# Attention stage: key-mask bias for four batches at a time, the two best experts found in the routing stage, and another order on TensorE and ScalarE

### What does this kernel compute?

```
scores = jnp.einsum('bhqd,bhkd->bhqk', q, k) / scale          # 16 heads of 8
scores = jnp.where(mask == 0, NEG, scores)                    # NEG = -1e9
attn = jax.nn.softmax(scores, axis=-1)
out = jnp.einsum('bhqk,bhkd->bhqd', attn, v)
...
gate_logits = xs @ Wg                                         # 8 experts
weights, sel = jax.lax.top_k(gate_logits, TOP_K)              # TOP_K = 2
weights = jax.nn.softmax(weights, axis=1)
...
x = x + jnp.tanh(g_xattn[0]) * _L0_xattn_ref(_layernorm(x), ctx, ctx, mask)
x = x + jnp.tanh(g_ffn[0]) * _L0_ffn_ref(_layernorm(x), ...)
```

### What does the change do?

Masks go into a buffer of two times four batches, on semaphores of their own. VectorE's `masks` stage converts four masks at once, finds the rows' maxima, scales them and forms the bias, one of these steps per turn at most (the last two share one). The factor that clears fully masked rows moves from VectorE to GpSimd, behind the power in `root1`. VectorE no longer takes the two best experts in the attention stage; the scores of all batches stay in a PSUM bank of their own, and the routing stage finds the two best with ten instructions over all batches and one that removes the best. On TensorE `turn_out` comes ahead of `turn_m`, and `pe_xnT` follows it; on ScalarE `act_xnT` comes ahead of the exponentials. Cut to its core:

```diff
+    cf[:, CF_D:CF_D + E] = E - np.arange(E)
...
-    mk = sb(keep, "mk", [P, 2, P], I32)
+    mk = sb(keep, "mk", [P, 2, 4, P], I32)
...
+    s_mk = [sem(keep, f"masks_in{k}") for k in range(2)]
...
-        q.dma_start(mk[:, i % 2, :], mask_d[i, 0]).then_inc(s_in[i % 2], 16)
+    def load_mask(q, i):
+        q.dma_start(mk[:, i // 4 % 2, i % 4, :], mask_d[i, 0]).then_inc(s_mk[i // 4 % 2], 16)
...
             pe.wait_ge(o["xn_ready"], i + 1)
-            wait(pe, o["score_read"], i)
+            if o["ps"] is not ps0:
+                wait(pe, o["score_read"], i)
             nc.tensor.transpose(o["ps"][:, 0:P], o["xn"][:, k % 2, :], ident).then_inc(o["xn_t"], 1)
...
             pe.wait_ge(o["xnT_ready"], i + 1)
-            nc.tensor.matmul(o["ps"][:, P:P + E], o["xnT"][:, k % 2, :], wr[l][:], start=True, stop=True).then_inc(o["score_mm"], 1)
+            to = o["ps"][:, P:P + E] if l else ps0[:, 256 + i * E:256 + (i + 1) * E]
+            nc.tensor.matmul(to, o["xnT"][:, k % 2, :], wr[l][:], start=True, stop=True).then_inc(o["score_mm"] if l else s_all, 1)
         return stage
...
-                 "av_done", "ao_ready", "out_t", "o_read", "o_step", "var2", "rstd2", "pool_step", "init_done", "x_step")
+                 "av_done", "ao_ready", "out_t", "o_read", "o_step", "var2", "rstd2", "pool_step", "init_done", "x_step", "pow_done")
...
+                def mask_load(i, k, h):
+                    wait(sp, s["mask_bits"], i // 4 - 1)
+                    if i > 1:
+                        load_mask(sp, i)
...
-                    wait(sp, s["mask_bits"], i - 1)
+                    wait(sp, s["var1"], i - 1)
...
                 def root1(i, k, h):
                     g.wait_ge(s["var1"], i + 1)
-                    g.tensor_tensor(rs[:, k, :], mv[:, k, 1:2], half[:], ALU.pow).then_inc(s["rstd1"], 1)
+                    wait(g, s["q_step"], 4 * i - 7)
+                    g.tensor_tensor(rsraw[:, k, :], mv[:, k, 1:2], half[:], ALU.pow).then_inc(s["pow_done"], 1)
+                    g.wait_ge(s["pow_done"], i + 1)
+                    g.wait_ge(s["row_any"], i // 4 + 1)
+                    g.tensor_tensor(rs[:, k, :], rsraw[:, k, :], anyk[:, i:i + 1], ALU.mult).then_inc(s["rstd1"], 1)
                 def root2(i, k, h):
...
                     wait(v, s["rstd1"], i - 1)
-                    wait(v, s_in[k], 48 * (h + 1))
+                    v.wait_ge(s_in[k], 32 * (h + 1))
                     ch = Chain(v, s["x_step"], i, 2)
...
                     v.tensor_scalar(mv[:, k, 1:2], mv[:, k, 1:2], LN_EPS, None, ALU.add).then_inc(s["var1"], 1)
-                    wait(v, s["mask_ready"], i - 1)
-                    v.tensor_scalar(nz[:, k, :], mk[:, k, :], 0.0, None, ALU.not_equal).then_inc(s["mask_bits"], 1)
+                def masks(i, k, h):
+                    g, four = i // 4, slice(i // 4 * 4, i // 4 * 4 + 4)
+                    if i % 4 == 0:
+                        v.wait_ge(s_mk[g % 2], 64 * (g // 2 + 1))
+                        wait(v, s["mask_ready"], g)
+                        v.tensor_scalar(nz[:], mk[:, g % 2], 0.0, None, ALU.not_equal).then_inc(s["mask_bits"], 1)
+                    elif i % 4 == 1:
+                        v.wait_ge(s["mask_bits"], g + 1)
+                        v.reduce_max(anyk[:, four], nz[:], AX.X).then_inc(s["row_any"], 1)
+                    elif i % 4 == 2:
+                        v.wait_ge(s["row_any"], g + 1)
+                        v.tensor_scalar(bigk[:, four], anyk[:, four], BIG, None, ALU.mult).then_inc(s["bias_step"], 1)
+                        yield
+                        v.wait_ge(s["bias_step"], g + 1)
+                        v.scalar_tensor_tensor(mb[:, four, :], nz[:], 1.0, bigk[:, four].unsqueeze(2).broadcast_to([P, 4, P]),
+                                               ALU.subtract, ALU.mult).then_inc(s["mask_ready"], 1)
                     yield
-                    v.wait_ge(s["mask_bits"], i + 1)
-                    v.reduce_max(anyk[:, k, 0:1], nz[:, k, :], AX.X).then_inc(s["row_any"], 1)
-                    yield
-                    v.wait_ge(s["row_any"], i + 1)
-                    ch = Chain(v, s["bias_step"], i, 1)
-                    yield from ch.step(v.tensor_scalar(anyk[:, k, 1:2], anyk[:, k, 0:1], BIG, None, ALU.mult))
-                    ch.end()
...
-                    v.tensor_scalar(mb[:, bass.ds(i, 1), :].rearrange("p a k -> p (a k)"), nz[:, k, :], 1.0, anyk[:, k, 1:2],
-                                    ALU.subtract, ALU.mult).then_inc(s["mask_ready"], 1)
-                    ch = Chain(v, s["q_step"], i, 5)
-                    yield from ch.step(v.tensor_tensor(rs[:, k, :], rs[:, k, :], anyk[:, k, 0:1], ALU.mult))
+                    ch = Chain(v, s["q_step"], i, 4)
                     yield from ch.step(v.tensor_scalar(qn[:], xs[:, bass.ds(i, 1), :].rearrange("p a d -> p (a d)"), mv[:, k, 0:1], rs[:, k, :],
...
-                skewed(B, [(0, lambda i, k, h: maxima(0, i, k)), [(4, norm1), (-6, dve_top(v, o))],
+                skewed(B, [(0, lambda i, k, h: maxima(0, i, k)), [(4, norm1), (6, masks)],
...
-                           (-1, lambda i, k, h: exps(0, i, k)), (-5, act_xnT(act, o)), (-1, lambda i, k, h: exps(1, i, k)),
+                           (-5, act_xnT(act, o)), (-1, lambda i, k, h: exps(0, i, k)), (-1, lambda i, k, h: exps(1, i, k)),
...
                 skewed(B, [(1, lambda i, k, h: turn(0, i, k)), (-6, pe_score(pe, o, 0)),
-                           (0, lambda i, k, h: first(0, i, k)), (-1, turn_m), (-3, turn_out), (1, lambda i, k, h: turn(1, i, k)),
-                           (-1, lambda i, k, h: second(0, i, k)), (0, lambda i, k, h: first(1, i, k)), (-5, pe_xnT(pe, o)),
+                           (0, lambda i, k, h: first(0, i, k)), (-3, turn_out), (-1, turn_m), (-5, pe_xnT(pe, o)),
+                           (1, lambda i, k, h: turn(1, i, k)),
+                           (-1, lambda i, k, h: second(0, i, k)), (0, lambda i, k, h: first(1, i, k)),
                            (-1, lambda i, k, h: second(1, i, k)), (-2, weigh)], slots=4)
...
                     eb = cf[:, CF_E:CF_E + E * B].rearrange("p (e t) -> p e t", e=E)
-                    ch(v.tensor_copy(topi[:], topi8[:, :, 0:2]))
-                    for k in range(2):
-                        ch(tt(oh[k][:], topi[:, :, k].unsqueeze(1).broadcast_to([P, E, B]), eb, ALU.is_equal))
+                    if l == 0:
+                        v.wait_ge(s_all, B)
+                        left = ps0[:, 256:512].rearrange("p (t e) -> p t e", e=E)
+                        down = cf[:, CF_D:CF_D + E].unsqueeze(1).broadcast_to([P, B, E])
+                        for k in range(2):
+                            best = oh[k][:].rearrange("p e t -> p t e")
+                            over = lambda x: x.unsqueeze(2).broadcast_to([P, B, E])
+                            ch(v.tensor_reduce(tops[:, k], left, AX.X, ALU.max))
+                            ch(tt(eq[:], left, over(tops[:, k]), ALU.is_equal))
+                            ch(tt(eq[:], eq[:], down, ALU.mult))
+                            ch(v.tensor_reduce(fst[:], eq[:], AX.X, ALU.max))
+                            ch(tt(best, down, over(fst[:]), ALU.is_equal))
+                            if k == 0:
+                                ch(v.scalar_tensor_tensor(rest[:], best, -3e38, left, ALU.mult, ALU.add))
+                                left = rest[:]
+                    else:
+                        ch(v.tensor_copy(topi[:], topi8[:, :, 0:2]))
+                        for k in range(2):
+                            ch(tt(oh[k][:], topi[:, :, k].unsqueeze(1).broadcast_to([P, E, B]), eb, ALU.is_equal))
                     tt(sel[:], oh[0][:], oh[1][:], ALU.add).then_inc(s_sel, 1)
...
-                        tt(wx[:], topv[:, :, 1], topv[:, :, 0], ALU.subtract).then_inc(s_wx, 1)
+                        tt(wx[:], tops[:, 1], tops[:, 0], ALU.subtract).then_inc(s_wx, 1)
                         v.wait_ge(s_we, 1)
```

More of the change, by code:

```diff
@@ L28 @@
 BIG = 1e9
-CF_ID, CF_UPI, CF_IOTA, CF_P, CF_E, CF_THR, CF_J, CF_U, CF_H, CF_W = 0, 128, 256, 384, 385, 641, 897, 897 + NT, 897 + 2 * NT, 901 + 2 * NT
+CF_ID, CF_UPI, CF_IOTA, CF_P, CF_E, CF_THR, CF_J, CF_U, CF_H, CF_D, CF_W = 0, 128, 256, 384, 385, 641, 897, 897 + NT, 897 + 2 * NT, 901 + 2 * NT, 909 + 2 * NT
 CB_ID, CB_UPS, CB_ONE, CB_TRI, CB_SEL, CB_T, CB_SELM, CB_W = 0, 128, 256, 384, 512, 544, 608, 616
@@ L192, in _ @@
                     load_tile(act, i)
+                    load_mask(act, i)
                 with nc.allow_non_contiguous_dma(reason="small weights, transposed on the way in"):
@@ L214, in _ @@
                 v.tensor_copy(bT[:], pb[:, 0:3 * E * FC])
+    st0 = ExitStack()
+    ps0 = ps(st0, "psR0")
+    s_all = sem(keep, "scores_done")
     def router_buffers(st, l):
@@ L221, in router_buffers @@
         o["xnT"] = sb(st, f"xnT{l}", [P, 2, P])
-        o["ps"] = ps(st, f"psR{l}")
+        o["ps"] = ps(st, f"psR{l}") if l else ps0
```

(15 more changed lines are left out.)

### What does the profiler show before the change?

The page is one execution under the profiler, slowest core; times in us unless marked ns, Lnnn a source line. Parts: engine busy times, 40 slices in busy tenths (PEclk is TensorE's granted clock), DMA queues, the critical chain, the costliest instruction groups (busy, mean ns, idle before and its releaser), DMA issues. The chain is left out here.

```text
span 1208.4 us, 29615 instructions
## 1 busy us (share of the span) xinstructions
PE 1004.3 (83%) x9865; PEld 814.7 (67%) x9865; DVE 789.9 (65%) x2896; ACT 537.3 (44%) x1509; POOL 574.5 (48%) x810
## 2 busy tenths in 40 slices
PE   2899999993777787758599996589999999999991
PEld 1465555552577776748344443389999999999991
DVE  4799999987465665668477877645555555554543
ACT  1566666662244443423366663134444444444440
POOL 2344444521277777668156664034444444444420
PEclk9899999996599999955599997589999999999996
DMA  6411111000011111122223331000000000000016
GB/s 173 101 35 38 37 37 37 24 13 10 14 51 51 51 49 51 45 73 75 70 65 110 105 92 53 0 23 26 26 26 25 26 26 26 26 25 26 26 20 215
DMA packets 66310, 60.35 MB, mean 50 GB/s; under 512 B 16848, under 2 KB 53936, under 8 KB 66160
## 3 DMA queue, kind: packets, MB, share of 16 engines
q1 hardware_dynamic: 48928, 39.40, 11.0%
q0 software_dynamic: 9088, 18.63, 5.3%
q10 hardware_dynamic: 8144, 0.42, 0.5%
HBM read 42.82 MB, written 15.60 MB: 48 GB/s over the span
## 5 line engine op out<-in xcount | busy, mean ns | idle before, releaser
L770 PE MATMUL pm_f<-in_f,w_f 128*128 128x128 f32 x3408 | 408.4, 277 | 1.0 <-DVE b_f L819 1.0
L792 ACT ACTIVATE in_f<-pm_f,b_f 128x128 f32<-128x128 f32 x852 | 242.8, 368 | 356.1 <-PE pm_f L770 356.1
L770 PEld LDWEIGHTS pm_f<-in_f,w_f 128*128 128x128 f32 x3408 | 395.3, 193 | 1.6 <-issue 1.6
L817 DVE COPY w_f<-wts 128x512 f32 (+1 forms) x355 | 212.9, 602 | 130.7 <-issue 85.1
L746 POOL DMA_INDIRECT results<-y_f,dst x142 | 144.5, 1017 | 227.8 <-DVE y_f L825 209.0
L742 POOL DMA_INDIRECT xg_f<-normed,src x142 | 171.4, 1207 | 124.1 <-SPq L737 72.4
L780 PE MATMUL pm_f<-w_f,in_f 128*128 128x128 f32 x1136 | 151.3, 276 | 0.6 <-ACT in_f L792 0.6
L780 PEld LDWEIGHTS pm_f<-w_f,in_f 128*128 128x128 f32 x1136 | 139.1, 193 | 1.3 <-ACT in_f L792 1.0
L825 DVE TENSOR_TENSOR y_f<-pm_f,b_f 128x128 f32<-128x128 f32 x142 | 40.5, 285 | 125.3 <-PE pm_f L780 124.1
L417 DVE TENSOR_REDUCE mx<-p 128x4 f32<-128x512 f32 x128 | 82.2, 683 | 8.0 <-PE p L512 7.1
L758 PE MATMUL pt_f<-cf,xg_f 128*128 128x128 f32 x142 | 43.2, 304 | 53.1 <-DMA xg_f<-normed,src 52.9
(11 more groups left out here) (235 smaller groups left out, 1758.8 us busy)
## 6 DMA issues: line engine op xcount, KB each, us to landing
wts<-in_L_ffn_W SPq DMA_DIRECT2D x56, 256.0 KB, 3.1
normed<-xn SPq DMA_DIRECT2D x64, 64.0 KB, 1.5
yg_b<-results SPq DMA_DIRECT2D x32, 128.0 KB, 2.0
wts<-results SPq DMA_DIRECT2D x8, 512.0 KB, 6.9
xg_f<-normed,src POOLq DMA_INDIRECT x142, 2.9
results<-y_f,dst POOLq DMA_INDIRECT x142, 2.3
wts<-in_L_ffn_W SPq DMA_DIRECT2D x1, 2048.0 KB, 8.6
out<-wts SPq DMA_DIRECT2D x4, 512.0 KB, 5.3
```

Of the source, the lines that this page charges most:

```text
L770: last = mm(to, wb[n][:, k, c * F + f * P:c * F + (f + 1) * P], act_in[n][:, k, c * P:(c + 1) * P], start=c == 0, stop=c == chunks - 1)
L792: last = nc.scalar.activation(act_in[n + 1][:, k, f * P:(f + 1) * P], pmm[n][k][:, f * P:(f + 1) * P], fn, bias=bb[n][:, k, f:f + 1])
L817: v.tensor_copy(wb[n][:, k, :], frm)
```

### How long did it take before?

| what | measured |
|---|---|
| time, median of 3 runs | 1212.25 us (1210.15 to 1212.66) |
| the profiled execution: its own time, its span | 1210.33 us, 1208.4 us |
| attention stage, 100 to 160 us of the span: PE, DVE, ACT, POOL busy | 56.28, 58.35, 40.99, 29.53 us of 60; granted TensorE clock 1.00 |
| one turn: from L530 at 150.10 us to L530 at 157.69 us | 7.59 us |
| small VectorE instructions of each batch there: L391, L401, L251, L254 (two), mean | 0.153, 0.146, 0.155, 0.066 and 0.165 us |
| routing stage, first VectorE instruction L641 | at 283.85 us |

### What was predicted before the run?

VectorE was taken to set the attention stage's pace before the change, TensorE after it. Shorter turns, longer routing and the attention tail summed as 1212.3 - 15 + 3.9 - 1 = 1200 us, range 1193 to 1208 us.

### Did it help?

The kernel now needs 1.0% more time.

The changed kernel took 1224.55 us (median of 4 runs, 1224.13 to 1224.94) beside 1212.28 us before: a ratio of 1.0105, 95% interval 1.0091 to 1.0118. It is 12.3 us slower. The profiled execution took 1224.18 us and spans 1222.2 us.

A forecast was written before the change was run, and what follows sets the result against it.

The forecast's parts named there:

- a turn of about 7.05 us: Attention stage: with TensorE then setting the pace, each turn would take about 7.05 us, 0.5 to 0.55 us less.
- the wait for the queries: Attention stage, TensorE: its wait for ScalarE's copy of the queries, 0.25 us a turn, would be filled by the output's turn.
- the wait for the maxima's copy: Attention stage, TensorE: the keys' turn must wait for the copy of the maxima, giving back part of the gain; not sized separately.
- its tail: End of the attention stage: no longer waiting for best-expert steps, it would give back about 1 us.
- The 28 turns: Attention stage: the saving per turn was counted over some 28 full turns, 15 us in all.
- The reason for ending slower: Attention stage: TensorE's new order waits on ScalarE, turn stays 7.59 us, longer routing shows, 1216 us; slower by over 0.2%: 0.08.
- VectorE's turn could shrink by about 0.9 us: Attention stage: lighter masks, row factor on GpSimd and no best experts could cut VectorE's 7.59 us turn by about 0.9 us.
- The routing chain: Routing stage: 1.1 us of steps become eleven dependent instructions, 5.0 us, all on the path, so 3.9 us are lost.

### Why was the prediction wrong?

**The main cause.** The prediction said faster, 1200 us; the kernel became slower, 1224.55 us against 1212.28 us. The cause is the new place of one short transpose on TensorE, `pe_xnT` (moved together with its copy on ScalarE; the two were not run apart). It reads the batch that VectorE norms as the last step of its turn. Placed ahead of the keys' turn and the first scores of the second half, it makes TensorE wait for the end of VectorE's turn before it does the work that VectorE's next maxima need, and so puts 2.7 us of TensorE and 5.3 us of VectorE one after the other: 7.92 us a turn instead of 7.59. With TensorE's and ScalarE's order of before put back and everything else kept, the kernel took 1209.60 us, 15 us less. With only those two early moves left in, it took 1225.89 us (ratio 1.0110), as much as the full change (1.0105). It is the wait and not the place: with the transpose left at its early place but given a batch normed one turn earlier, TensorE's wait for VectorE was gone, the turn was 7.66 us and the kernel took 1217.97 us. That is near the 1216.61 us (7.66 us a turn) of the kernel with the output's turn alone left ahead of the maxima's turn.

**The step that failed: "a turn of about 7.05 us".** I counted TensorE's order as a string of gaps to be filled: the wait for the queries is filled, the wait for the maxima's copy comes partly back. I looked at what `pe_xnT` could fill and not at what it waits for. Before, it stood late in TensorE's turn (at 153.61 us, for a batch normed by 151.71 us), and the trace from 100 to 220 us showed no wait ahead of it:

```profile
L232 PE MATMUL psR<-cf,xn 128*128 128x128 f32 x16 | 5.3, 329 | 0.0
```

That absence was a property of its place. The new wait was 0.72 us in each turn (11.5 us in 120). In the prediction's accounts the attention stage should have given back 16 us with its tail; it cost 9.3 us. The 28 turns were too many as well: in the trace of before only 21 turns took 7.58 or 7.59 us, and the three from 52.98 us on took 7.15 us already.

**The reason for ending slower was named in part.** The prediction's way to end slower was that the new order makes TensorE wait on ScalarE for as long as was saved, at 1216 us. In the changed kernel's own trace TensorE shows no wait for ScalarE from 100 to 220 us; the wait for VectorE has taken its place. But the mechanism is real: with the transpose put back but the output's turn still ahead of the maxima's turn, TensorE waited 0.46 us a turn for ScalarE's copy of the maxima and the kernel took 1216.61 us. It is not the main term, and the order's two costs do not add: up to the first routing instruction the early transpose alone costs 14.4 us, the output's turn ahead of the maxima's turn alone 9.0 us, both together 16.3 us. That each ties TensorE earlier to the end of VectorE's turn would explain this; it is not shown.

**"VectorE's turn could shrink by about 0.9 us".** The mask steps fell as sized, from 1.10 to 0.47 us a batch (0.5 was foreseen). But with the order of before a turn shrank by only 0.15 us, to 7.44 us, with VectorE still busy 115.2 of 120 us: 7.14 us a turn against 7.38 before. Part of the relief is eaten on VectorE itself: three small instructions on the row maxima took 0.99 us together (0.277, 0.334 and 0.376 us) where they had taken 0.67 us before:

```profile
L427 DVE CAST m<-mr 128x16 bf16<-128x16 f32 x16 | 4.1, 259 | 0.0
L426 DVE TENSOR_TENSOR mr<-mx,m 128x16 f32<-128x16 f32 x16 | 4.1, 255 | 0.0
...
L425 DVE CAST m<-mx 128x16 bf16<-128x16 f32 x16 | 2.6, 160 | 0.0
```

In the turn of the kernel before at 154 us, GpSimd's two subtractions of the key splitting ran beside a maxima reduction and the mask bias, and the three beside its copies; with the old order put back and the mask steps gone, the three fall mostly beside the subtractions and casts. With the splitting left out from the third batch on, and the old order kept, the three took 0.50 us, VectorE was busy 6.59 us a turn, and the turn was 7.15 us, with TensorE as the limit (busy 115.6 us and waiting 4.3 us of 120); 7.05 us were foreseen for it in the new order. The kernel before was not run without the splits, so how much they cost it is open.

**The routing chain** was right in kind and nearly in size: 3.9 us were foreseen, 4.4 us measured (5.53 against 1.15 us), the rest being the two comparisons that write their result turned (0.59 us instead of 0.42) and the removal of the best (0.58 us). It is all on the path. With the order of before, putting the experts' choice back into the attention stage too gave 1207.65 instead of 1209.60 us; the steps cost 4.0 us there, so this move shows no gain.

**The sum with measured terms.** Lighter VectorE with the old order: -7.0 us up to the routing stage (283.85 to 276.83), of which 4.0 us are the best-expert steps that left it. New order: +16.3 us (276.83 to 293.12). Routing: +4.4 us. Together +13.7 us, beside +13.85 us between the two profiled executions (1210.33 and 1224.18 us) and +12.3 us between the medians.

### What carries over to other kernels?

Before moving an instruction up in an engine that works in strict order, ask what it waits for and who writes that last: an operand that was "always ready" was ready because of the place. If the writer's next input comes from instructions behind the moved one, the move closes a loop, and the turn becomes the loop's length however the small gaps are filled. When an engine is to be relieved, check which other engine its remaining small instructions will then run beside.

### What did the runs show of the hardware?

In the kernel with the old order put back, GpSimd's splitting of the keys lengthened small VectorE instructions up to about twofold: a cast of 128x16 took 0.168 us in the mean without the splits and 0.376 us with them, a second one 0.167 and 0.277 us, and a two-input subtraction of the same size 0.168 and 0.334 us. The large reductions that read PSUM did not change (0.684 and 0.683 us). It matters beside which instruction the cast runs: it took 0.40 us when it began during a GpSimd subtraction, and 0.16 to 0.17 us beside a GpSimd cast. Two turns of that run, VectorE and GpSimd (start us, us):

```profile
114.84 0.53 POOL L365 TENSOR_TENSOR kr<-cx,kx 128x128 f32<-128x128 f32 x1
115.00 0.40 DVE L453 CAST m<-mx 128x16 bf16<-128x16 f32 x1
...
129.69 0.17 DVE L453 CAST m<-mx 128x16 bf16<-128x16 f32 x1
129.72 0.29 POOL L366 CAST kx<-kr 128x128 bf16<-128x128 f32 x1
```

The Trainium skill's page "SBUF — State Buffer", section "Who interferes with whom", says that VectorE and GpSimd share one pair of SBUF ports, which for casts in a two-port mode the one that issues first holds for its whole instruction, that an instruction with two SBUF inputs contends with GpSimd's reads, and that reductions do not contend. The trace agrees in part: the casts of 128x16 (0.168 to 0.376 us) and the subtraction of that size (0.168 to 0.334 us) grew and the reductions did not, but a cast of 128x256 (0.294 us without the splits, 0.279 us with them) and a subtraction of 128x128 (0.293 and 0.278 us) did not grow, although GpSimd's steps ran beside them. No run here shows the ports themselves.
